# The row of inverse norms by a DVE block transpose and two DMAs in place of a PE transpose

## The diff under test

The PE transpose of the inverse norms goes away in the loop's slots. DVE turns the column (broadcast to 32 columns) in blocks of 32 by 32, SP stores one partition of each block (4 x 32 values) to a scratch in DRAM, waits, and loads the 128 values back, broadcast to all partitions. The mask product and the language edges of graph m (`l_edges_by_row`) move to the head of slot m + 1, with `add_x` and `x1_low` (which stood at the end of slot m) ahead of them. The reciprocal of the row sums goes from POOL (a power) to DVE (`invert`), the floor of the language sums becomes a function of its own (`floor_l`) at the head of the POOL slot, and `k_mix` and `k_full` follow `v_low`. The exponential now waits for the transposes and no longer for the language edges. The four last graphs keep the PE transpose.

```diff
@@ -94,6 +94,8 @@
         gauss = sb("gauss", [P, P])
         kmix = sb("kmix", [P, P])
         kmat = sb("kmat", [P, P])
+        norm_turned = sb("norm_turned", [P, 2, 32])
+        norm_cols = sb("norm_cols", [P, 2, P])
 
         half_sq = sb("half_sq", [P, 2])
         neg_half_sq = sb("neg_half_sq", [P, 2])
@@ -151,6 +153,7 @@
         p_mm, p_out, diag, p_down_set = sem("p_mm"), sem("p_out"), sem("diag"), sem("p_down_set")
         floor_set, norm_set, bias_set, share_set = sem("floor_set"), sem("norm_set"), sem("bias_set"), sem("share_set")
         turned = sem("turned")
+        block_turned, norm_out, norm_in = sem("block_turned"), sem("norm_out"), sem("norm_in")
         end_var1, end_rstd1, end_var2, end_rstd2 = (sem(f"end_{what}") for what in ("var1", "rstd1", "var2", "rstd2"))
         over_norm, gauss_exp = sem("over_norm"), sem("gauss_exp")
         edges_l, edges_g = sem("edges_l"), sem("edges_g")
@@ -163,6 +166,8 @@
         var_set, rstd_set, shift_set, y_set = sem("var_set"), sem("rstd_set"), sem("shift_set"), sem("y_set")
 
 
+        norm_dram = nc.dram_tensor("norm_scratch", [2, C, 32], F32, kind="Internal").ap()
+
         w_raw = [xt[:, :], work[:, :], xn[:, :], rows[:, :]]
         w_dram = [wlang_d, wgrav_d, wv_d, wot_d]
         hu_flat = [hu[:, k].rearrange("p g c b l n -> p (g c b l n)") for k in range(2)]
@@ -299,9 +304,17 @@
 
             for m in range(B + 4):
                 load_ahead(m)
+                if m < END:
+                    sp.wait_ge(block_turned, m + 1)
+                    sp.dma_start(norm_dram[m % 2], norm_turned[0:P:32, m % 2, :]).then_inc(norm_out, 16)
                 if m >= 4:
                     sp.wait_ge(y_set, m - 3)
                     sp.dma_start(out_d[m - 4], y[:, m % 2, :]).then_inc(y_free[m % 2], 16)
+                if m < END:
+                    sp.wait_ge(norm_out, 16 * (m + 1))
+                    if m >= 2:
+                        sp.wait_ge(edges_l, m - 1)
+                    sp.dma_start(norm_cols[:, m % 2, :], norm_dram[m % 2].rearrange("c n -> (c n)").partition_broadcast(P)).then_inc(norm_in, 16)
             for k in range(2):
                 sp.wait_ge(y_free[k], 16 + 16 * (B // 2))
 
@@ -426,7 +439,10 @@
                 pe.wait_ge(p_out, g + 1)
                 turn_onto(s[:, 0:P], p_tile(g)[:, 0:P])
                 pe.wait_ge(p_down_set, g + 1)
-                turn_onto(s[:, P:2 * P], down_tile(g)[:, :])
+                down = turn_onto(s[:, P:2 * P], down_tile(g)[:, :])
+                if g < END:
+                    down.then_inc(turned, 1)
+                    return
                 pe.wait_ge(norm_set, g + 1)
                 pe.transpose(s[:, 2 * P:3 * P], inv_norm[:, g % 2:g % 2 + 1].broadcast_to([P, P]),
                              ident[:, :]).then_inc(turned, 1)
@@ -587,7 +603,9 @@
             def distance_exp(g):
                 if g >= END:
                     act.wait_ge(edges_g, g)
-                act.wait_ge(edges_l, g + 1)
+                    act.wait_ge(edges_l, g + 1)
+                else:
+                    act.wait_ge(turned, g + 1)
                 act.wait_ge(bias_set, g + 1)
                 act.activation(gauss[:, :], s_bank(g)[:, P:2 * P], ACT.Exp, scale=inv_s2,
                                bias=exp_bias[:, g % 2:g % 2 + 1]).then_inc(gauss_exp, 1)
@@ -766,6 +784,24 @@
                 dve.scalar_tensor_tensor(edges[:, g % 2, 0, :], s_bank(g)[:, 0:P], 0.0, edges[:, g % 2, 1, :],
                                          ALU.max, ALU.mult, accum_out=degree[:, g % 2, 0:1]).then_inc(edges_l, 1)
 
+            def turn_norm(g):
+                dve.wait_ge(norm_set, g + 1)
+                if g >= 2:
+                    dve.wait_ge(norm_out, 16 * (g - 1))
+                dve.transpose(norm_turned[:, g % 2, :], inv_norm[:, g % 2:g % 2 + 1].broadcast_to([P, 32])).then_inc(block_turned, 1)
+
+            def invert(g):
+                dve.wait_ge(deg_floor, g + 1)
+                dve.reciprocal(recip[:, g % 2, :], floored[:, g % 2, :]).then_inc(deg_recip, 1)
+
+            def l_edges_by_row(g):
+                dve.wait_ge(norm_in, 16 * (g + 1))
+                dve.tensor_tensor(norm_cols[:, g % 2, :], norm_cols[:, g % 2, :], mask[:, :], ALU.mult).then_inc(over_norm, 1)
+                dve.wait_ge(over_norm, g + 1)
+                dve.wait_ge(gauss_exp, g + 1)
+                dve.scalar_tensor_tensor(edges[:, g % 2, 0, :], s_bank(g)[:, 0:P], 0.0, norm_cols[:, g % 2, :],
+                                         ALU.max, ALU.mult, accum_out=degree[:, g % 2, 0:1]).then_inc(edges_l, 1)
+
             def normal_1(g):
                 if g < END - 2:
                     dve.wait_ge(rstd_set, g + 1)
@@ -796,12 +832,22 @@
                 dve.bn_stats(stats[:, 0, :], res1[:, :]).then_inc(stats1, 1)
 
             for m in range(END):
+                if m >= 2:
+                    add_x(m - 2)
+                if m >= 3:
+                    x1_low(m - 3)
+                if m >= 1:
+                    l_edges_by_row(m - 1)
                 diagonals(m)
                 if m >= 1:
-                    k_mix(m - 1)
+                    invert(m - 1)
                 v_low(m)
                 if m >= 1:
+                    k_mix(m - 1)
                     k_full(m - 1)
+                if m >= 2:
+                    spread_1(m - 2)
+                turn_norm(m)
                 if m >= 3:
                     add_bias(m - 3)
                 if m >= 2:
@@ -809,21 +855,18 @@
                 hu_low(m, 0)
                 if m >= 3:
                     mean_2(m - 3)
-                norm_row(m)
                 if m >= 1:
                     kt_low(m - 1)
-                l_edges(m)
                 hu_low(m, 1)
                 if m >= 2:
                     normal_1(m - 2)
                 g_edges(m)
-                if m >= 1:
-                    add_x(m - 1)
-                if m >= 2:
-                    x1_low(m - 2)
-                if m >= 1:
-                    spread_1(m - 1)
-
+
+            add_x(END - 2)
+            x1_low(END - 3)
+            l_edges_by_row(END - 1)
+            invert(END - 1)
+            spread_1(END - 2)
             k_mix(END - 1)
             diagonals(END)
             k_full(END - 1)
@@ -958,21 +1001,25 @@
             def floors(g):
                 p = g % 2
                 pool.wait_ge(ident_set, 1)
-                pool.wait_ge(edges_l, g + 1)
-                pool.tensor_scalar(floored[:, p, 0:1], degree[:, p, 0:1], inv_norm[:, p:p + 1], EPS,
-                                   ALU.mult, ALU.max)
-                pool.wait_ge(ident_set, 1)
                 pool.wait_ge(edges_g, g + 1)
-                pool.tensor_scalar(floored[:, p, 1:2], degree[:, p, 1:2], EPS, None, ALU.max).then_inc(deg_floor, 1)
+                pool.tensor_scalar(floored[:, p, 1:2], degree[:, p, 1:2], EPS, None, ALU.max)
 
                 pool.wait_ge(ident_set, 1)
                 pool.wait_ge(norm_set, g + 1)
                 pool.tensor_scalar(share[:, p, 0:1], inv_norm[:, p:p + 1], w_l, None, ALU.mult).then_inc(share_set, 1)
 
+            def floor_l(g):
+                p = g % 2
+                pool.wait_ge(ident_set, 1)
+                pool.wait_ge(edges_l, g + 1)
+                pool.tensor_scalar(floored[:, p, 0:1], degree[:, p, 0:1], inv_norm[:, p:p + 1], EPS,
+                                   ALU.mult, ALU.max).then_inc(deg_floor, 1)
+
             def coefs(g):
                 p = g % 2
-                pool.wait_ge(deg_floor, g + 1)
-                pool.tensor_tensor(recip[:, p, :], floored[:, p, :], powers[:, 1, :], ALU.pow).then_inc(deg_recip, 1)
+                if g >= END:
+                    pool.wait_ge(deg_floor, g + 1)
+                    pool.tensor_tensor(recip[:, p, :], floored[:, p, :], powers[:, 1, :], ALU.pow).then_inc(deg_recip, 1)
                 pool.wait_ge(deg_recip, g + 1)
                 pool.wait_ge(share_set, g + 1)
                 pool.tensor_tensor(coef[:, p, :], recip[:, p, :], share[:, p, :], ALU.mult).then_inc(coef_set, 1)
@@ -1008,24 +1055,31 @@
                                    ALU.subtract).then_inc(x1_lo, 1)
 
             for m in range(END):
+                if m >= 4:
+                    shifts(m - 4)
+                if m >= 1:
+                    floor_l(m - 1)
+                    coefs(m - 1)
                 norms(m)
                 if m >= 2:
                     deviations(m)
                 for q in low_half(m):
                     split_ht(q)
                 floors(m)
-                coefs(m)
-                if m >= 3:
-                    shifts(m - 3)
-
+
+            floor_l(END - 1)
+            coefs(END - 1)
+            shifts(END - 4)
...
```

More of the change, by code:

```diff
@@ L1024, in _ @@
             floors(END)
+            floor_l(END)
             coefs(END)
@@ L1028, in _ @@
             floors(END + 1)
+            floor_l(END + 1)
             coefs(END + 1)
@@ L1035, in _ @@
             floors(END + 2)
```

(2 more changed lines are left out.)

## The program it belongs to

```python
zn = z_l / jnp.maximum(jnp.linalg.norm(z_l, axis=-1, keepdims=True), EPS)
A_l = jnp.maximum(jnp.einsum('bnd,bmd->bnm', zn, zn), 0.0) * not_eye
d2 = jnp.maximum(sq + jnp.swapaxes(sq, -1, -2) - 2.0 * jnp.einsum('bnd,bmd->bnm', z_g, z_g), 0.0)
A_g = jnp.exp(-d2 / (2.0 * sigma * sigma)) * not_eye
K = w_l * _row_stochastic_causal(A_l, causal_mask) + (1.0 - w_l) * _row_stochastic_causal(A_g, causal_mask)
out = jnp.einsum('bnm,bmd->bnd', K, v)
out = jnp.einsum('bnd,ed->bne', out, W_O)
x = _layernorm(x + out)
x = _layernorm(x + (jnp.einsum('bnf,nm->bmf', x, adj) + bias))
```

## Where the time went without the edit

| what | value |
|---|---|
| median of 3 runs | 1207.36 us (1207.23 to 1209.04) |
| profiled execution, its own time | 1207.61 us |
| span of the profile | 1205.8 us |
| PE busy | 1185.7 us (98%) |
| DVE busy | 1084.2 us (90%) |
| ACT busy | 702.5 us (58%) |
| POOL busy | 744.1 us (62%) |
| PE on the chain that ended last | 94% of the span |

### Profiler output for the unedited kernel

How to read it: one execution, slowest core, us unless ns; L and a number is a source line. 1 busy time by engine, 2 the same in 40 slices (tenths; PEclk the granted TensorE clock), 3 DMA queues, 4 the chain that set the end, 5 groups by cost and what they waited for, 6 DMA issues and landing times.

```text
span 1205.8 us, 20649 instructions
## 1 busy us (share of the span) xinstructions
PE 1185.7 (98%) x6178; PEld 1007.9 (84%) x6178; DVE 1084.2 (90%) x2973; ACT 702.5 (58%) x1450; POOL 744.1 (62%) x1574
## 2 busy tenths in 40 slices
PE   8999999999999999999999999999999999999995
PEld 7788888888888888888888888888888888888883
DVE  6379999999999999999999999999999999999987
ACT  5555565565565665565655556656556556556553
POOL 3445666666666656666666566666566665666657
PEclk9999999999999999999999999999999999999997
DMA  6112232222322222222222223222223223222111
GB/s 227 64 44 79 89 96 88 91 91 74 97 97 82 94 88 80 88 96 93 88 84 90 86 88 97 88 86 91 80 90 100 83 94 90 74 94 97 54 62 61
DMA packets 58142, 106.51 MB, mean 88 GB/s; under 512 B 6576, under 2 KB 6704, under 8 KB 58032
## 3 DMA queue, kind: packets, MB, share of 16 engines
q1 hardware_dynamic: 58032, 105.21, 26.6%
HBM read 71.63 MB, written 33.55 MB: 87 GB/s over the span
## 4 chain that ended last, share of the span: by engine, by line
PE 94%; POOL 2%; DVE 1%; DMA 1%; issue 1%; ACT 0%; SPq 0%; POOLq 0%; DVEq 0%
PE v_ps L364 29%; PE hu_ps L351 19%; PE s_ps L405 15%; PE hu_ps L354 12%; PE kv_ps L394 7%; PE l_ps L420 7%; PE s_ps L385 2%; PE s_ps L431 1%; PE s_ps L436 1%; DMA adj<-adj_dram 1%; DVE hu L668 1%; PE s_ps L339 0%; POOL rstd L1000 0%; POOL x L1007 0%; PE kv_ps L339 0%
## 5 line engine op out<-in xcount | busy, mean ns | idle before, releaser
L364 PE MATMUL v_ps<-vo_w,ht 128*128 128x512 f32 x1512 | 378.2, 399 | 0.0
L364 PEld LDWEIGHTS v_ps<-vo_w,ht 128*128 128x128 f32 x1512 | 274.7, 188 | 53.6
L351 PE MATMUL hu_ps<-ht,u_hi 128*128 128x512 f32 x1016 | 274.6, 392 | 1.1 <-DVE hu L668 1.1
L351 PEld LDWEIGHTS hu_ps<-ht,u_hi 128*128 128x128 f32 x1016 | 182.8, 189 | 32.8 <-DVE hu L668 1.6
L405 PEld LDWEIGHTS s_ps<-hu,ht 128*128 128x128 f32 x1512 | 198.0, 191 | 9.8
L405 PE MATMUL s_ps<-hu,ht 128*128 128x256 f32 x1512 | 201.0, 283 | 0.0
L569 ACT ACTIVATE hu<-hu_ps 128x512 fp32r<-128x512 f32 x248 | 148.0, 597 | 79.0 <-PE hu_ps L354 79.0
L354 PE MATMUL hu_ps<-ht,u_lo 128*128 128x512 f32 x634 | 185.9, 391 | 0.0
L954 POOL TENSOR_SCALAR var_eps<-moments 128x2 f32<-128x2 f32 (+1 forms) x122 | 27.8, 228 | 246.8 <-DVE moments L754 246.8
L668 DVE TENSOR_TENSOR hu<-hu_ps,hu 128x512 fp32r<-128x512 f32 x254 | 170.2, 670 | 5.4 <-ACT hu L549 5.0
L912 POOL TENSOR_TENSOR ht<-xt,ht 128x512 fp32r<-128x512 f32 x128 | 170.7, 1345 | 1.6 <-ACT ht L512 1.6
(11 more groups left out here) (163 smaller groups left out, 2061.6 us busy)
## 6 DMA issues: line engine op xcount, KB each, us to landing
xt<-xt_dram SPq DMA_DIRECT2D x128, 256.0 KB, 3.0
xn<-x_dram SPq DMA_DIRECT2D x128, 256.0 KB, 2.7
out_dram<-rows SPq DMA_DIRECT2D x128, 256.0 KB, 2.0
xt<-w_lang_dram SPq DMA_DIRECT2D x4, 256.0 KB, 3.5
work<-w_grav_dram SPq DMA_DIRECT2D x1, 1024.0 KB, 7.9
xn<-w_v_dram SPq DMA_DIRECT2D x1, 1024.0 KB, 10.1
rows<-w_ot_dram SPq DMA_DIRECT2D x1, 1024.0 KB, 12.3
bias<-bias_dram SPq DMA_DIRECT2D x1, 256.0 KB, 9.2
```

Source lines behind the costliest of these rows:

```text
L351: pe.matmul(ps[:, :], u_hi[:, kind, d, c, :], ht[:, 0, (m // C) % 2, d, :, :], start=(d == 0), stop=False)
L364: mm = pe.matmul(v_bank(m)[:, :], ht[:, a, (m // GROUP) % 2, c, m % GROUP, :], vo_w[:, b, c, :], start=(c == 0 and (a, b) == VALUE_PASSES[0]),
```

## Forecast, written ahead of the run

PE set the pace, DVE almost as full and the limit after the change: about 0.75 us added against 0.29 free, near 9.3 us a slot, 0.3 over before times 124, plus 35 us; predicted 1240 us, range 1193 to 1264.

## On the chip

New time over old: 1.0593, so slower.

The kernel with the change took 1279.48 us (median of 4 runs, 1278.93 to 1279.76) against 1207.32 us before (median of 4 runs). The ratio is 1.0593, 95% interval 1.0576 to 1.0610: 72 us slower.

A forecast was written before the change was run, and what follows sets the result against it.

The forecast's parts named there:

- the new reciprocal: On DVE, one of two more small instructions, each estimated at about 0.1 us a slot beyond overlap.
- DVE would become the limit: In the loop's slots DVE, not PE, sets the pace, near 9.3 us a slot; slower had chance 0.69.
- PE would gain about 0.1 us a slot: Without the transpose of the norms PE could do a slot in 8.87 us instead of 8.97 us.
- The wait ahead of the layer norm: On DVE after the second aggregation: POOL's deviation still sets the gap once edges and norm row leave; about 0.4 us a slot.
- the sum of what DVE gains: Added to DVE's slot: small instructions about 0.2, back-to-back pair 0.15, wait for POOL's deviation 0.4, together 0.75 us.
- the pair of mask product and language edges: Back to back on DVE, the second waits for the first to drain; with lost overlap estimated at 0.15 us a slot.
- 0.29 us free: DVE's idle time a slot, waiting for the first layer's product, that would be left at PE's new pace; 0.39 before.
- The two small instructions: Block transpose and reciprocal added on DVE, about 0.1 us each beyond overlap, together about 0.2 us a slot.
- the DMA round trip: The norms' store to DRAM and load back: has most of a slot and should land in time.
- The other side named in the forecast: Waits absorbed where DVE is idle most, DVE just keeps up, PE's saving arrives whole: 1195 us; faster had chance 0.25.
- That POOL has too much work: Rival from the follow-up experiments, no chance given: POOL's chain of small columns is the limit; covered waits would reappear elsewhere.

## Looking back

### Why the direction was right and the size was not

The main cause: the change reordered the list of DVE, which was almost as full as PE, so that DVE waits for POOL in two places of every slot. It waits 0.48 us ahead of the first layer norm, because the norm row and the language edges that used to fill the time of POOL's deviation stand elsewhere now, and 0.19 us ahead of the new reciprocal, which needs POOL's floor of a sum formed just before. With DVE work moved into both places, and all else as in the change, the kernel took 1200.96 us instead of 1279.48 us and was 0.6% faster than before (1208.56 us in the same series; ratio 0.9938, 0.9923 to 0.9953).

- That DVE would become the limit, and the kernel slower, was right. The chain that ended last went from 94% PE to 63% DVE, and PE's slot grew from 8.96 to 9.53 us.
- That PE would gain about 0.1 us a slot was right, but it shows only where DVE keeps up: with both waits covered the slot was 8.88 us, against 8.96 us before.
- The wait ahead of the layer norm was forecast, at 0.4 us a slot, and measured 0.48 us (0.50 us with the overlap lost there). Work moved into that gap alone brought the time from 1279.48 to 1219.42 us.
- The step that failed is the sum of what DVE gains: 0.75 us a slot by the forecast, 1.0 us measured (the slot grew by 0.57 us, after 0.43 us of free time was used up). The forecast entered the new reciprocal at about 0.1 us of work and no wait. In fact it waits for POOL: the floor starts 0.17 us after the end of the language edges (604.82 to 604.99 us in one slot of its trace) and takes 0.41 us, and only the two diagonals stand on DVE in between. With the overlap lost there this cost 0.27 us a slot, and covering it alone brought the time from 1279.48 to 1247.94 us.
- That this one term is as large as the whole miss of the sum is luck, for four smaller misses cancel. The wait ahead of the layer norm was put 0.10 us too low, and 0.09 us of `k_mix` and `k_full`, which now stand back to back, was left out; against that the pair of mask product and language edges was put 0.13 us too high, and the rest of the list became 0.08 us shorter.
- The sum was also closed badly. 0.75 us against 0.29 us free is 0.46 us over PE's new slot of 8.87 us, which is 9.33 us and 0.36 us over before, or 45 us and some 1252 us; the forecast rounded it to 0.3 us and 35 us. Closed rightly, the sum would still have been 27 us short of the 72 us measured.
- The two small instructions were sized right: reciprocal and block transpose took 0.20 us of DVE's slot together. The back-to-back pair of mask product and language edges was sized at 0.15 us more than before and cost 0.02 us. The lost overlap is there: from the start of the product to the next start on DVE pass 0.32 us, against 0.23 us before. But before, DVE stood idle for another 0.07 us a slot behind the product (7.2 us in 101 slots), and that is gone.
- That the DMA round trip lands in time was right: 0.3 us of waits in 94 slots. With the PE transpose back in place of block transpose and DMAs, and the new order kept, the kernel still took 1267.12 us.
- The other side named in the forecast, in which DVE just keeps up and PE's saving arrives whole at 1195 us, did not come in this order; with both waits covered it nearly did, at 1201 us.

That POOL has too much work, and DVE's waits only show it, is ruled out: with the wait for the deviation covered the time fell to 1219.42 us, with the wait for the floor covered to 1247.94 us, with both to 1200.96 us, and no other wait of DVE for POOL took their place. What costs time is how long POOL's answer takes, and only where DVE has nothing else to do meanwhile.

### What to carry to other kernels

A busy share under 100% does not mean that an engine has room: with a list in order, what counts is how much of its idle time is spent waiting for the limiting engine, and here that was 0.39 us of a slot of 8.96 us. When work is moved on such an engine, look at both ends: what the work used to cover at its old place (the way over POOL took 1.44 us in the slots shown of before and after, with more or less work on DVE meanwhile), and what result, fresh from another engine, is now read too soon at the new place. The repair was the order of a few calls, and it turned 6% slower into 0.6% faster.

### What the runs showed of the hardware

A small instruction of POOL became more than twice as long by its place. The column of shifts (128x1) had a median of 302 ns before and 689 ns after, where it runs beside a DVE subtraction. Timeline of the kernel after:

```profile
603.62 0.68 DVE L686 TENSOR_TENSOR x<-work,x 128x512 fp32r<-128x512 f32 x1
...
603.85 0.69 POOL L1031 TENSOR_SCALAR shift<-moments,rstd 128x1 f32<-128x1 f32 x1
```

The column ends 0.24 us after the subtraction, about its own length where nothing holds it up (267 ns at the least). In the kernel after, 120 of the 128 columns of shifts start during such a subtraction and take 567 to 692 ns; the other eight take 267 to 483 ns. In the kernel before none starts during one. The Trainium skill, page "SBUF — State Buffer", section "Who interferes with whom", says that a DVE instruction with two inputs in SBUF contends with a GpSimd instruction that reads SBUF, and that the port pair they share is an exclusive lock; this trace agrees, with both inputs of the subtraction in SBUF and 689 ns beside 302 ns. It cost nothing in the slot shown: POOL's next instruction had to wait for the language edges until 604.99 us.
